# A selective scan whose input products move to TensorE and output products to GpSimd, and a windowed attention that puts half of its masks on the powers

**Trace summary.** The page is one execution under the profiler, slowest core; times in us unless marked ns, Lnnn a source line. Parts: engine busy times, 40 slices in busy tenths (PEclk is TensorE's granted clock), DMA queues, the critical chain, the costliest instruction groups (busy, mean ns, idle before and its releaser), DMA issues.

```text
span 1714.0 us, 23951 instructions
## 1 busy us (share of the span) xinstructions
PE 1288.9 (75%) x8790; PEld 772.5 (45%) x8790; DVE 987.3 (58%) x1758; ACT 665.8 (39%) x1249; POOL 652.0 (38%) x643
## 2 busy tenths in 40 slices
PE   5467777423677378887778579979988999957997
PEld 2123332211454134444357334455555556646996
DVE  7899989842111688878543544366545554523333
ACT  3654243120333237757822325642323223211442
POOL 1278878276466340000032400025512440061443
PEclk9679898756888669989988779999999999978999
DMA  6257667011221431111001232141000000011112
GB/s 217 101 178 258 219 220 277 1 55 45 83 84 57 153 133 56 58 48 42 9 26 26 90 114 62 45 163 54 1 0 1 0 1 1 1 41 28 44 40 92
DMA packets 75445, 133.80 MB, mean 78 GB/s; under 512 B 12723, under 2 KB 39670, under 8 KB 74688
## 3 DMA queue, kind: packets, MB, share of 16 engines
q1 hardware_dynamic: 66400, 115.97, 20.2%
q0 software_dynamic: 8064, 13.87, 2.5%
q10 hardware_dynamic: 864, 2.43, 0.4%
HBM read 96.22 MB, written 38.38 MB: 79 GB/s over the span
## 4 chain that ended last, share of the span: by engine, by line
PE 47%; issue 17%; DVE 12%; POOL 7%; SPq 5%; ACT 5%; DMA 3%; another core or an unknown queue 3%; POOLq 0%; DVEq 0%; ACTq 0%
PE ps L3704 6%; PE ps L1752 5%; POOL sb_arena L1018 5%; PE ps L3716 3%; DVE sb_arena L1818 3%; PE ps L2119 2%; SPq L68 2%; ACT sb_arena L2066 2%; PE ps L2102 2%; PE ps L3016 2%; PE ps L3013 2%; PE ps L3005 1%; PE ps L2989 1%; PE ps L3007 1%
## 5 line engine op out<-in xcount | busy, mean ns | idle before, releaser
L1818 DVE TENSOR_REDUCE sb_arena<-ps 128x2 f32<-128x1024 f32 (+2 forms) x192 | 211.3, 1131 | 60.9 <-PE ps L2347 33.7
L2066 ACT ACTIVATE sb_arena<-ps 128x512 f32<-128x512 f32 (+1 forms) x320 | 160.2, 554 | 58.6 <-PE ps L2119 54.7
L644 PE MATMUL ps<-sb_arena,sb_const 128*128 128x512 f32 x256 | 136.8, 679 | 28.6 <-DVE sb_arena L837 28.6
L831 DVE TENSOR_TENSOR_SCAN sb_arena<-ps,sb_arena 128x1024 f32<-128x1024 f32 x64 | 144.9, 2280 | 4.3 <-issue 2.6
L1850 POOL CAST sb_arena<-sb_arena 128x8 bf16<-128x8 f32 (+2 forms) x32 | 6.5, 203 | 294.7 <-DVE sb_arena L1818 150.7
L1752 PE MATMUL ps<-sb_arena 128*32 128x256 f32 (+3 forms) x1856 | 118.2, 363 | 0.4 <-ACT sb_arena L2300 0.2
L1116 POOL DMA_INDIRECT xe<-sb_arena x80 | 79.6, 995 | 50.5 <-issue 30.5
L644 PEld LDWEIGHTS ps<-sb_arena,sb_const 128*128 128x128 f32 x256 | 56.2, 221 | 94.4 <-issue 53.8
L1478 POOL DMA_INDIRECT y<-sb_arena x80 | 77.7, 972 | 54.9 <-ACT sb_arena L1432 34.0
L3861 DVE TENSOR_TENSOR sb_arena<-sb_arena,ps 128x512 f32<-128x512 f32 x60 | 41.2, 688 | 96.9 <-PE ps L3704 54.7
L1018 POOL TENSOR_TENSOR sb_arena<-sb_Wreg,sb_arena 128x1024 f32<-128x1024 f32 x32 | 78.1, 2463 | 39.1 <-DMA sb_arena<-bcrows 30.8
(11 more groups left out here) (477 smaller groups left out, 2929.9 us busy)
## 6 DMA issues: line engine op xcount, KB each, us to landing
sb_arena<-bcrows SPq DMA_DIRECT2D x80, 512.0 KB, 6.3
xe<-sb_one SPq DMA_DIRECT2D x31, 260.0 KB, 8.9
sb_Wreg<-e0w SPq DMA_DIRECT2D x24, 256.0 KB, 7.1
sb_arena<-xe SPq DMA_DIRECT2D x16, 325.0 KB
y<-sb_zero SPq DMA_DIRECT2D x20, 256.0 KB, 6.5
sb_arena<-y SPq DMA_DIRECT2D x4, 1024.0 KB, 9.3
sb_Wreg<-e1w SPq DMA_DIRECT2D x16, 256.0 KB, 2.8
sb_Wreg<-e3gu SPq DMA_DIRECT2D x1, 4096.0 KB, 12.8
```

What stands on the lines that cost most here:

```text
L644: t = e.matmul(k.b(self.Y + c), k.c("ident"), self.hc[i % 4][:, c * 512:(c + 1) * 512], start=False, stop=n == 15)
L831: e.tensor_tensor_scan(self.hh[i % 3], k.pair(2 * (i % 2)).rearrange("p c t -> p (c t)"), self.dB[i % 3], 0.0, MUL, ADD).then_inc(S.scan.s ...
L1818: e.tensor_reduce(dst, src, AX.X, MAX).then_inc(S.mxr.sem, 1)
L2066: e.activation(self.PT[s % 4][:, 2 * h:2 * h + 2, 0:n], bank[:, :, 0:n], ACT.Exp, scale=self.scale).then_inc(S.ex.sem, 1)
```

**Old kernel.**

| what | value |
|---|---|
| median of 3 runs (lowest, highest) | 1709.69 us (1703.46, 1715.01) |
| the profiled execution | 1715.85 us, span 1714.0 us |
| busy share of the span: PE, DVE, ACT, POOL | 75%, 58%, 39%, 38% |
| stretch 200 to 250 us (scan): PE, DVE, POOL busy, granted clock | 38.21, 44.97, 37.29 us, 0.90 |
| stretch 1050 to 1100 us (windowed attention): PE, DVE, ACT busy, granted clock | 48.18, 23.84, 26.82 us, 1.00 |
| stretch 1200 to 1250 us (f32 matmuls without a gap): PE busy, granted clock | 50.00 us, 1.00 |
| GpSimd's product of 128x1024 numbers in the scan, mean | 2350 ns |

**Reference program.**

```python
# Mamba: E = 256 channels in two blocks of 128, N = 16 states, 2 x 1024 positions
u2 = silu(conv(u) + conv_b)
dt_lo, Bm, Cm = split(u2 @ W_xp)
dt = softplus(dt_lo @ W_dt + b_dt);  A = -exp(A_log)
def step(h, inp):
    dA = exp(dt_t[..., None] * A)
    h = dA * h + (dt_t * u_t)[..., None] * B_t[:, None, :]
    y_t = einsum('ben,bn->be', h, C_t)
y = (ys + u2 * D_param) * silu(z);  x + res_scale * (y @ W_out)
# windowed attention: softmax over the keys with 0 <= query - key < 64 (WINDOW = 64)
```

**Change tried.** In Mamba the items are ordered so that the two blocks of channels alternate. dt u is turned by TensorE (8 transposes each) and copied back by ScalarE; B is turned too, ScalarE builds eight 128x128 diagonal matrices for each state, and TensorE makes dt u times B in eight f32 matmuls of 128 columns, into the pair of banks that held the decays. The decays go to SBUF. GpSimd makes all 64 products with C, and VectorE only scans. The bf16 split of C, the selection matmuls and the loads of B's rows go away.

In the windowed attention every second score step (odd s) has no mask matmuls and four whole matmuls in place of eight by halves; VectorE takes the minimum of its powers and a table of 0 and a large number. The powers have four buffers in place of two, and the products with the values follow two steps behind in place of one.

```diff
+    Y = [4, 6]
     def item(self, i):
-        return i // 32, i // 16 % 2, i % 16
+        return i // 32, i % 2, i // 2 % 16
+    def turn_du(self, e, w, n):
...
+        for c in range(8):
+            sc = slice(128 * c, 128 * c + 128)
+            t = e.transpose(view[:, sc], self.du[b][:, eb, sc], k.c("ident"))
+        t.then_inc(S.dT.sem, 1)
+    def times_b(self, e, w, i):
...
+        if i == 36:
+            w.wait_ge(S.ox, 1)
+        w.wait_ge(S.duc, 2 * b + eb + 1)
+        w.wait_ge(S.dg, i // 2 + 1)
+        w.wait_ge(S.scan, i - 1)
+        for c in range(8):
+            sc = slice(128 * c, 128 * c + 128)
+            t = e.matmul(view[:, sc], self.du[b][:, eb, sc], self.diag[i // 2 % 2][:, sc], start=True, stop=True)
+        t.then_inc(S.dB.sem, 1)
     def add_y(self, e, w, i):
-        self.wait_hc(w, i)
+        k, S, (b, eb, n) = self.k, self.S, self.item(i)
+        w.wait_ge(S.hcp, i + 1)
         for c in range(2):
-            t = e.matmul(k.b(self.Y + c), k.c("ident"), self.hc[i % 4][:, c * 512:(c + 1) * 512], start=False, stop=n == 15)
+            t = e.matmul(k.b(self.Y[eb] + c), k.c("ident"), self.hc[i % 3][:, c * 512:(c + 1) * 512], start=False, stop=n == 15)
     def pe(self, e, w):
-        for i in range(64):
...
+        for i in range(2, 67):
+            if i == 36:
+                self.project_out(e, w, 0)
+            if i < 64:
+                self.times_b(e, w, i)
+            if i - 3 in (32, 33):
+                self.start_y(e, w, i - 33)
+            if i >= 3:
+                self.add_y(e, w, i - 3)
     def dve(self, e, w):
-        self.rest_dve(e, w, 0)
-        self.last_dve(e, w, 0)
...
-            e.tensor_tensor_scan(self.hh[i % 3], k.pair(2 * (i % 2)).rearrange("p c t -> p (c t)"), self.dB[i % 3], 0.0, MUL, ADD).then_inc(S.scan.sem, 1)
-            if not self.on_pool(i):
-                e.tensor_tensor(self.two(self.hc[i % 4]), self.two(self.hh[i % 3]), k.pair(self.C), MUL).then_inc(S.hcv.sem, 1)
+            e.tensor_tensor_scan(self.hh[i % 4], self.dA[i % 3], k.pair(2 * (i % 2)).rearrange("p c t -> p (c t)"), 0.0, MUL, ADD).then_inc(S.scan.sem, 1)
+    def diagonal(self, e, w, m):
...
+        for c in range(8):
+            t = e.activation(self.diag[m % 2][:, 128 * c:128 * c + 128], k.c("ident"), ACT.Identity, scale=self.BT[:, b, c, n:n + 1])
+        t.then_inc(S.dg.sem, 1)
     def pool(self, e, w):
         for i in range(64):
-            e.tensor_tensor(self.dB[i % 3], self.du[b][:, eb, :], self.Bs[i % 4], MUL).then_inc(S.dB.sem, 1)
+            e.tensor_tensor(self.hc[i % 3], self.hh[i % 4], self.Cs[m % 4], MUL).then_inc(S.hcp.sem, 1)
...
 class WindowAttention(Attention):
-    lag, end_lag, pv_lag, slots, st_in_slots, sums = 8, 2, 1, 3, True, [6, 7]
+    lag, end_lag, pv_lag, pv_batch, slots, st_in_slots, sums = 8, 2, 2, 1, 3, True, [6, 7]
+    def masks_after(self, s):
+        return s % 2 == 1
+    def mask_dve(self, e, w, s):
+        S, n = self.S, self.ss[s][3]
+        p = self.PT[s % 4][:, :, 0:n]
+        w.wait_ge(S.limit, 1)
+        w.wait_ge(S.ex, s + 1)
+        e.tensor_tensor(p, p, self.limit[:, 0:n].unsqueeze(1).to_broadcast([128, 4, n]), ALU.min).then_inc(S.mk.sem, 1)
+    def pv_pe(self, e, w, s):
+        w.wait_ge(self.S.mk, (s + 1) // 2)
+        super().pv_pe(e, w, s)
     def scores_pe(self, e, s, banks):
+        if self.masks_after(s):
+            for j in range(2):
+                for h in range(2):
+                    r = slice(64 * h, 64 * h + 51)
+                    m = e.matmul(banks[:, h, j, 0:n], KK[r, j, q0:q0 + 128], Q[r, j, q0:q0 + n], start=True, stop=True, skip_group_check=True)
+            return m
```

More of the change, by code:

```diff
@@ L439 @@
 class Mamba:
-    SLOTS = [(0, 1), (2, 3)]
-    C, Y = 4, 6
+    Y = [4, 6]
     def __init__(self, k):
@@ L461, in __init__ @@
         self.bc = A.take(2048).rearrange("p (b t) -> p b t", b=2)
-        self.low = A.take(1024)
-        self.bcs = A.take(1024).bitcast(BF16).rearrange("p (b t) -> p b t", b=2)
-        self.mid = A.take(512).bitcast(BF16)
+        self.BT = A.take(256).rearrange("p (b c n) -> p b c n", b=2, n=16)
         self.wxp = A.take(2 * 104).rearrange("p (e c) -> p e c", e=2)
@@ L473, in __init__ @@
             g_win=16, g_wxp=16, g_wout=16, stats=4, eps=1, sd=2, rs=2, xnv=12, xnp=4, tp=4, fxv=2, fxa=2, Aexp=1, Aneg=1, Dd=2,
-            ip=4, conv=4, u2=4, zp=4, sz=4, zcp=2, xp=2, bc=2, bw=32, hi=1, sub=2, md=1, stk=1, low=2, lw=1, hi1=1, md1=1, stk1=1, lw1=1,
+            ip=4, conv=4, u2=4, zp=4, sz=4, zcp=2, xp=2, bc=2, bw=32, bt=1, btc=1, dT=4, duc=4, dg=32,
             dtm=4, sabs=4, tm=2, tma=2, ex1=4, up1=4, ln=4, tq=4, tr=4, dt=4, du=4, p1=1, res=16,
-            B0=256, B1=256, B2=256, B3=256, C0=128, C1=128, csp=48, dA=64, dB=64, scan=64, hcv=48, hcp=16, acc=64,
+            C0=128, C1=128, C2=128, C3=128, dA=64, dB=64, scan=64, hcp=64, acc=64,
             yd=4, gate=4, op=2, ox=2)
+        self.C = [S.C0, S.C1, S.C2, S.C3]
         self.ready = (S.stats, 4)
-        self.ends = [(S.op, 2), (S.stats, 4), (S.res, 16), (S.dB, 64), (S.hcp, 16)]
+        self.ends = [(S.op, 2), (S.stats, 4), (S.res, 16), (S.dB, 64), (S.hcp, 64)]
     def two(self, v):
@@ L507, in wait_m @@
             w.wait_ge(self.S.tma, n - 1)
[L509 to L512, removed]
     def rows_out(self, e, w, b):
@@ L517, in rows_out, with load_c @@
         e.dma_start(self.rows[b], self.bc[0:32, b, :]).then_inc(self.S.bw.sem, 16)
[L519 to L529, removed]
+    def load_c(self, e, w, m):
+        S = self.S
+        w.wait_ge(S.bw, 16 * (m // 16 + 1))
+        w.wait_ge(S.du, 4 if m >= 3 else 0)
+        w.wait_ge(S.hcp, 2 * m - 6)
+        e.dma_start(self.Cs[m % 4], self.rows[m // 16, 16 + m % 16:17 + m % 16, :].to_broadcast([128, 1024])).then_inc(self.C[m % 4].sem, 16)
     def sp(self, e, w):
@@ L539, in sp @@
         self.rows_out(e, w, 0)
[L540 to L543, removed]
+        for m in range(3):
+            self.load_c(e, w, m)
         self.rows_out(e, w, 1)
[L545 to L553, removed]
+        for m in range(3, 32):
+            self.load_c(e, w, m)
+            if m < 19:
+                clear_rows(k, e, w, k.dram("y0", 8192)[512 * (m - 3):512 * (m - 2)], 512, k.zeroed)
+            elif m < 23:
+                clear_rows(k, e, w, k.dram("y1", T)[512 * (m - 19):512 * (m - 18)], 512, k.zeroed)
+            if m >= 20:
                 w.wait_ge(S.gate, 2)
                 w.wait_ge(S.op, 1)
-                load_w_part(k, e, "e0", i - 38)
+                load_w_part(k, e, "e0", 2 * m - 40)
+                load_w_part(k, e, "e0", 2 * m - 39)
     def transposes(self, e, w, c):
@@ L606, in project_dt, with turn_b @@
         t.then_inc(S.dtm.sem, 1)
-    def spread_c(self, e, w, i):
-        k, S, (b, eb, n) = self.k, self.S, self.item(i)
[L610 to L618, removed]
+    def turn_b(self, e, w):
+        k, S = self.k, self.S
+        w.wait_ge(S.bc, 2)
+        w.wait_ge(k.g_const, 16)
+        w.wait_ge(S.zcp, 1)
+        for b in range(2):
+            for c in range(8):
+                at = 128 * b + 16 * c
+                t = e.transpose(k.b(6)[:, at:at + 16], self.bc[0:16, b, 128 * c:128 * c + 128], k.c("ident")[0:16, 0:16])
+        t.then_inc(S.bt.sem, 1)
+    TURNED = [6, 4, 6, 4]
+    def turn_du(self, e, w, n):
+        k, S, b, eb = self.k, self.S, n // 2, n % 2
+        w.wait_ge(S.du, n + 1)
+        if n == 0:
+            w.wait_ge(S.btc, 1)
+        elif n == 1:
+            w.wait_ge(S.sabs, 4)
+            w.wait_ge(S.tma, 2)
+        else:
+            w.wait_ge(S.duc, n - 1)
+        view = k.pair(self.TURNED[n]).rearrange("p c t -> p (c t)")
+        for c in range(8):
[3 more added lines that the diff above has]
+    def times_b(self, e, w, i):
+        k, S, (b, eb, n) = self.k, self.S, self.item(i)
+        view = k.pair(2 * (i % 2)).rearrange("p c t -> p (c t)")
+        if i == 0:
+            w.wait_ge(S.zcp, 2)
+        if i == 1:
+            w.wait_ge(S.sabs, 3)
+            w.wait_ge(S.tma, 1)
+        if i == 36:
[7 more added lines that the diff above has]
+        t.then_inc(S.dB.sem, 1)
     def start_y(self, e, w, g):
@@ L623, in start_y @@
         w.wait_ge(S.Dd, 2)
-        w.wait_ge(S.gate, g)
-        w.wait_ge(S.ox, b if eb == 0 else 0)
+        if b:
+            w.wait_ge(S.gate, eb + 1)
+        else:
+            w.wait_ge(S.duc, 4 - eb)
         for c in range(2):
-            t = e.matmul(k.b(self.Y + c), self.Dd[:, eb, :], self.u2[b][:, eb, c * 512:(c + 1) * 512], start=True, stop=False)
+            t = e.matmul(k.b(self.Y[eb] + c), self.Dd[:, eb, :], self.u2[b][:, eb, c * 512:(c + 1) * 512], start=True, stop=False)
         t.then_inc(S.yd.sem, 1)
+    OUT = [0, 6]
     def project_out(self, e, w, b):
@@ L633, in project_out @@
         w.wait_ge(S.gate, 2 * b + 2)
+        if b == 0:
+            w.wait_ge(S.scan, 35)
         for j in range(8):
             for eb in range(2):
```

(159 more changed lines are left out.)

46 lines of the change are left out of this document (5 added, 41 removed).

**Effect.** Change in run time: +0.36%.

The changed kernel took 1716.45 us (median of 40 runs, 1707.43 to 1724.78) against 1710.64 us for the kernel before (40 runs, 1696.87 to 1718.12). The ratio is 1.0036, with a 95% interval of 1.0023 to 1.0048: 6 us slower, small but clear of noise. The forecast was 7 us faster. The ratios in this document are those on record with their 95% intervals; they need not be the quotients of the medians beside them.

What follows compares the result with a forecast made beforehand. The scan's bound was to pass from VectorE to TensorE at 3.52 us an item. The scan's +2 us and 9 us saved in the windowed attention made 7 us less: 1703 us, between 1680 and 1730.

Steps and rivals of the forecast that it cites:

- The regular step: In the scan, TensorE takes 1.8 us for products with B and 1.72 us for adding up, 3.52 us an item.
- The middle: Midway in the scan, two first terms of y take 3.4 us, the projection 3.6 us, waiting for its output about 1.5 us.
- The start of the scan: Scan total: 64 items make 225 us, 234 us with the middle; 0 to 8 us more than the old loop.
- The clock: In the scan, TensorE keeps the old 0.90 clock; an item takes 3.9 us, 25 us more in all, 1728 us.
- The bf16 split: Before the first scan, the split leaves VectorE and gives up to 5 us back; scan taken as +2 us.
- The diagonals: On ScalarE in the scan, diagonal blocks cost 4 x 0.48 us an item, 3.0 us with a decay of 1.12 us.
- The windowed attention: 32 unmasked score steps save TensorE 12 to 15 us; 9 us counted, since VectorE works in order and slots are shared.

**Why the prediction failed.**

**What happened.** The kernel got slower by 6 us (ratio 1.0036) because the rebuilt scan costs more than the rebuilt attention gives. The forecast had 2 us more for the scan and 9 us less for the attention; the traces have 7.5 us more at Mamba's output and 3.3 us less, so both terms were off, by 5.5 and 5.7 us. With the new scan alone the kernel took 1723.4 us against 1713.1 us, ratio 1.0074 (1.0043 to 1.0105); with the new attention alone 1709.1 us, ratio 0.9993 (0.9970 to 1.0015). The scan traded a bound for one of the same size: VectorE at 225.0 us from the first to the last of 64 scans before, TensorE at 231.9 us after. What made it longer is its start. With the second half's turn of dt u and the first half's first terms of y left out, the scans took 225.5 us and the kernel 1710.3 us, ratio 1.0004 (0.9979 to 1.0028). The gap is wider than what one scan varies by: the old one took 225.0 and 222.2 us in its two traces, the new one 230.8 to 231.9 us in the four that keep it whole.

**The regular step: right.** The forecast gave TensorE 1.8 us for the products with B and 1.72 us for adding up, 3.52 us an item. The chain shows 1.78 and 1.72 us, 3.50 us, at a granted clock of 1.00. The middle came out too: 3.44 us of first terms, 3.58 us of projection and 1.36 us of waiting for its output, where 3.4, 3.6 and 1.5 us were forecast. That TensorE sets the step is shown: with half of the products left out an item took 2.61 us and the kernel about 55 us less. "FP8 and Floating Point Precision" in the Trainium skill says under TensorE Precision Notes that a true f32 matmul takes four passes through the array; at 2.4 GHz four passes of 1024 columns would be an estimate of 1.71 us, and the trace agrees, with 1.72 us for 1024 columns in two matmuls and 1.78 us in eight.

**The start of the scan: the step that failed.** The forecast let the regular step run from the first item, counted only the two first terms of y in the middle, and put the scan at 0 to 8 us more, 2 us after a credit told of below. Measured, the last scan started 8.3 us later and Mamba's output was 7.5 us later, the upper end of that span with no credit. The kernel's chain from the first product to the third item's product is 81.93 to 95.18 us, 13.25 us, where two items of 3.52 us were counted, 7.04 us: 6.2 us too few. Three things stand in it. The first two items' products took 6.60 us at a granted clock of 0.55, where as many instructions take 3.57 us later: 3.0 us. The turn for the second half and its copies hold TensorE for 3.0 us (88.53 to 91.51 us). The other two first terms took 3.67 us. Against that the first two items' adding up, 3.44 us, comes only later. From the first product to the last adding up (81.93 to 324.5 us) TensorE took about 242 us, where 234 were forecast. Leaving the turn and the first terms out shortened the stretch of scans by 6.4 us; what the low clock costs by itself was not tested, the 3.0 us are a difference of two rows.

**The clock: right in the step, missed in the start.** The forecast's way to a slower kernel, that TensorE keeps a clock of 0.90 and loses 25 us, did not come true; from 88.5 us on it is at 1.00, the 2.4 GHz level. But in the 23.5 us before its first product it was busy for 3.94 us, at 0.54, and it began the scan at 0.55, near the 1.2 GHz level. "TensorE: Matmul & The Clock Gate" in the Trainium skill says in Part 1 that the throttled clock is the default and that activity releases it; these rows agree.

**The bf16 split: nothing came back.** Up to 5 us were credited for the split's subtractions, which were taken to leave VectorE before the first scan. The kernel before runs each of the two subtractions twice, once for each half (min/median/max ns, first and last start):

```profile
L744 DVE TENSOR_TENSOR sb_arena<-sb_arena x2: 1216/2262/3308, 41.0 to 100.4; 96x1024 f32<-96x1024 f32 x2
L751 DVE TENSOR_TENSOR sb_arena<-sb_arena x2: 1218/1628/2037, 50.8 to 116.7; 32x1024 f32<-32x1024 f32 x2
```

The two long ones, 3.31 and 2.04 us, ran at 100.4 and 116.7 us, inside the stretch of scans and its 225.0 us; only 2.4 us stood ahead of it. And the first scan started at 85.8 us in place of 84.4 us: VectorE was done with its earlier work at 84.2 us and then waited 1.58 us for the products, whose way is now copies of the turned dt u (1.81 us), a decay (1.05 us), eight diagonal blocks (2.34 us) and the products at the low clock, all one behind the other.

**The diagonals: priced too dear, without effect on the step.** They were priced at 0.48 us each, from a scaling with two pointer operands; eight took 2.34 us, 0.29 us each. ScalarE did not set the regular step; only the first eight blocks stand in the chain, ahead of the first product. "ScalarE: Activation LUTs" in the Trainium skill, under What ACT_TABLE_LOAD costs, gives 186 ns plus 0.833 ns an element, 93 ns for a pointer operand and an overlap of 93 ns between neighbours, which makes an estimate of 0.29 us for 128 elements with one pointer; the trace agrees.

**The windowed attention: the direction right, the size too large.** The forecast was 9 us less, with VectorE's order and the shared slots as the limit; loads and clock were not in it. TensorE's busy time in the stretch did fall by 8.7 us, from 104.8 to 96.1 us, but its idle time rose from 2.7 to 8.1 us, and the stretch went from 107.5 to 104.2 us. The eight traces differ in the clock at which TensorE enters the stretch:

| kernel | stretch, us | granted clock, first 6 us | granted clock, whole stretch |
|---|---|---|---|
| before | 107.5 | 0.50 | 0.97 |
| new scan alone (old attention) | 108.3 | 0.50 | 0.97 |
| whole change | 104.2 | 0.50 | 0.94 |
| work left out at the scan's start | 105.0 | 0.50 | 0.94 |
| new attention alone | 99.2 | 1.00 | 0.98 |
| half of the products with B | 100.9 | 1.00 | 0.98 |
| minimum of 4 elements in place of 768 | 100.1 | 0.52 | 0.97 |
| later keys not loaded | 94.9 | 1.00 | 1.00 |

Among those that enter at 0.50 the new attention saves 2.5 to 4.1 us; the 8.3 us of the kernel with the attention alone hold a start at 1.00, worth about 3 us (an estimate: half the speed for 6 us), and the time of that kernel does not tell 5 us of gain from none. What takes part of the gain back are the loads of queries and keys for the later groups, issued one behind the other: with the whole change TensorE waited for keys three times, 4.1 us in all and the last time until 1064.36 us, and ran at a clock of 0.50 from then to 1070.1 us. With the later keys not loaded the stretch took 4.3 to 6.0 us less than in the two other traces that enter at 1.00. That the minimum costs anything is not shown: with 4 elements the stretch took 4.1 us less than with the whole change, but the time no less (ratio 1.0038 beside 1.0036).

**Open.** In whole times the gain of the attention is only bounded: beside the new scan it brings the ratio from 1.0074 to 1.0036, about 6.5 us, beside the old one from 1 to 0.9993, about 1 us, and the intervals hold both. With the later keys not loaded the ratio was 1.0023 (1.0002 to 1.0044), so the price of the loads is shown in the traces and not in the times. What sets the clock at which an execution enters the attention stays open. Moving the start's work into TensorE's idle time ahead of the scan was not tried.

**What to carry to other kernels.**

When a change moves work to another engine, sum that engine's step first, and then follow its chain from the first item on: what has to stand in front of the regular step, at which clock the engine comes into it, and what else is queued there. Compare like with like: the old 3.57 us an item was an average (225.0 us over 63 items) that held everything in the stretch, the new 3.50 us is a bare step, and the new average is 3.68 us (231.9 us over 63 items). Where an engine gets less to do, as TensorE in this attention, look for the transfers that it may now run into, and at how long the queue takes to issue them, not only at their bytes. And before two traces of a stretch are compared, look at the clock with which each enters it.

**What the runs showed that was not expected.**

- The name that a wait carries can be wrong by almost all of it: 59.6 us of the scan's idle time were put down to the decay on ScalarE, and 0.3 us of that stayed when TensorE alone had less to do. The decay waits for an earlier scan, that scan for its products on TensorE, and so the slowest engine hides behind the last in the ring.
- Issuing one load of queries or keys (32 to 96 KB) kept the queue for about 0.67 us, so that a group's loads took several microseconds of the queue, while the stretch moved no more than 52 GB/s.
- The same attention code took 104.2 and 105.0 us in two traces that entered it at half clock and 99.2 and 100.9 us in two that entered it at full clock, as large a difference as the edits tried on it made.
- The traffic of the scan's transfers fell from 219 to 116 GB/s, and the scan still got longer: no load was on its chain any more, and another engine had become the bound.
